# K in two block columns for the scores of a multi-query attention, and one wait for each score bank

## What was changed

`kp` gets a second block column: `[P, 3, 2, S]`. Column 0 has the even heads' K rows (0 to 63) and zeros below, column 1 the odd heads' rows (64 to 127) and zeros above. A product now takes all 128 rows of `qp[b]` at once and two block columns as the moving operand, so that its output is the even head and the odd head side by side in one bank. The banks of a unit now divide its pairs of heads and no longer even from odd; each bank is one mask matmul and then 2 products of 256 columns (`k` % 3 = 0) or 1 of 512, and it waits for its own maximum of the unit before. `shifted_scores` uses one block column for each bank with all 128 rows, and each bank waits for its own exp. `k_low` writes the two columns with two DVE instructions. The larger `kp` lies in tiles 3 and 4 of `w_d` (`KP_J` = 3): they are copied to DRAM behind the other spills, zeroed where needed by POOL, and read back after the last shifted scores. The key-step table that used to be built in `kp` has its own buffer `steps`.

```diff
+    KP_J = SEC[1]
+    spill_d = nc.dram_tensor("down_part", (P, 2 * 2 * D), F32, kind="Internal").ap()
-    kp = place("kp", [P, 3, S], F32R, 4)
+    steps = place("steps", [P, S], F32R, 4)
+    at[0] = wd_at + KP_J * 2 * D * 4
+    kp = place("kp", [P, 3, 2, S], F32R, 4)
...
             for n in (1, 2):
                 part = w_sec[n][:, :, :, :, :].bitcast(F32).rearrange("p a k g n -> p (a k g n)")
                 sp.dma_start(spill[n], part).then_inc(spilled, 16)
+            d_part = w_d[:, KP_J:KP_J + 2, :, :].bitcast(F32).rearrange("p j a n -> p (j a n)")
+            sp.dma_start(spill_d, d_part).then_inc(d_spilled, 16)
             sp.wait_ge(spilled, 32)
...
             sp.wait_ge(a_st, 2 * NU * B)
+            sp.dma_start(d_part, spill_d).then_inc(d_refilled, 16)
             sp.wait_ge(a_pv, NO * B)
...
             pool.wait_ge(spilled, 32)
+            pool.wait_ge(d_spilled, 16)
+            pool.wait_ge(down_ok, NJ + 2)
+            pool.wait_ge(w_zeros, 2)
+            nc.gpsimd.memset(kp[64:128, :, 0, :].bitcast(F32), 0.0).then_inc(k_gaps, 1)
+            pool.wait_ge(k_gaps, 1)
+            nc.gpsimd.memset(kp[0:64, :, 1, :].bitcast(F32), 0.0).then_inc(k_gaps, 1)
             pool.wait_ge(up_ok, NJ + 4)
+            pool.wait_ge(k_gaps, 2)
...
-                h0, heads = (4 * o, 4) if u == 0 else (4 * o + 2 * u - 2, 2)
-                for s in range(2):
-                    dve.wait_ge(a_s, 2 * e + s + 1)
-                    nc.vector.tensor_reduce(nm[:, min(u, 1), 2 * h0 + s:2 * (h0 + heads) + s - 1:2],
-                                            bank[6 + s][:, :].rearrange("p (h n) -> p h n", h=heads),
+                for i in range(2):
+                    h0, rows = (4 * o + 2 * i, 4) if u == 0 else (4 * o + 2 * u - 2 + i, 2)
+                    dve.wait_ge(a_s, 2 * e + i + 1)
+                    nc.vector.tensor_reduce(nm[:, min(u, 1), 2 * h0:2 * h0 + rows],
+                                            bank[6 + i][:, :].rearrange("p (h n) -> p h n", h=rows),
                                             AX_X, ALU.max, negate=True).then_inc(a_max, 1)
...
-                nc.vector.scalar_tensor_tensor(out=kp[:, b % 3, :], in0=two[:, 0, :].bitcast(F32),
-                                               scalar=pmask[:, 0:1], in1=rest, op0=ALU.mult, op1=ALU.add)\
-                    .then_inc(a_kp, 1)
+                for u in range(2):
+                    rows = slice(64 * u, 64 * u + 64)
+                    nc.vector.scalar_tensor_tensor(out=kp[rows, b % 3, u, :], in0=two[rows, 0, :].bitcast(F32),
+                                                   scalar=pmask[rows, 0:1], in1=rest[rows, :],
+                                                   op0=ALU.mult, op1=ALU.add).then_inc(a_kp, 1)
...
+                if s == 2 and j == KP_J:
+                    pe.wait_ge(d_refilled, 16)
...
-                else:
-                    pe.wait_ge(a_max, 2 * (NU * b + k))
-                heads = 4 if u == 0 else 2
-                for s in range(2):
-                    ps = bank[6 + s][:, :].rearrange("p (h n) -> p h n", h=heads)
-                    nc.tensor.matmul(ps[:, :, 4 * P // heads - P:], ident_b[:, :],
-                                     causal[:, :].unsqueeze(1).to_broadcast([P, heads, P]),
+                rows, keys, tile = (4, P, 0) if u == 0 else (2, S, 1)
+                for i in range(2):
+                    if k >= 1:
+                        pe.wait_ge(a_max, 2 * (NU * b + k - 1) + i + 1)
+                    ps = bank[6 + i][:, :].rearrange("p (r n) -> p r n", r=rows)
+                    nc.tensor.matmul(ps[:, :, keys - P:], ident_b[:, :],
+                                     causal[:, :].unsqueeze(1).to_broadcast([P, rows, P]),
                                      start=True, stop=False, skip_group_check=True)
-                for i in range(heads):
-                    for s in range(2):
-                        rows = slice(64 * s, 64 * s + 64)
-                        w = 4 * P // heads
-                        h = 4 * o + i if u == 0 else 4 * o + 2 * u - 2 + i
-                        ins = nc.tensor.matmul(bank[6 + s][:, i * w:(i + 1) * w],
-                                               qp[b][rows, h, min(u, 1) * P:(min(u, 1) + 1) * P],
-                                               kp[rows, b % 3, 0:w], start=False, stop=(i == heads - 1),
+                    for r in range(0, rows, 2):
+                        h = 4 * o + 2 * i + r // 2 if u == 0 else 4 * o + 2 * u - 2 + i
+                        ins = nc.tensor.matmul(ps[:, r:r + 2, :], qp[b][:, h, tile * P:(tile + 1) * P],
+                                               kp[:, b % 3, :, 0:keys], start=False, stop=(r == rows - 2),
                                                skip_group_check=True)
-                        if i == heads - 1:
-                            ins.then_inc(a_s, 1)
+                    ins.then_inc(a_s, 1)
...
-                if e >= 1:
-                    pe.wait_ge(a_exp, 2 * e)
-                else:
+                if e == 0:
                     pe.wait_ge(h_ok, 2 * NJ)
                 heads = 2 if u < 2 else 4
                 for s in range(2):
-                    rows = slice(64 * s, 64 * s + 64)
+                    if e >= 1:
+                        pe.wait_ge(a_exp, 2 * e - 1 + s)
                     if u < 2:
-                        w, q = kp[rows, b % 3, 0:P], qp[b][rows, 4 * o + 2 * u:4 * o + 2 * u + 2, :]
+                        w, q = kp[:, b % 3, s, 0:P], qp[b][:, 4 * o + 2 * u:4 * o + 2 * u + 2, :]
                     else:
-                        w, q = kp[rows, b % 3, P:S], qp[b][rows, 4 * o:4 * o + 4, P:S]
+                        w, q = kp[:, b % 3, s, P:S], qp[b][:, 4 * o:4 * o + 4, P:S]
```

More of the change, by code:

```diff
@@ L93, in macaron_block @@
     w_near = place("w_near", [P, 2, KT, 2, SECW[0]], F32R, 4)
+    wd_at = at[0]
     w_d = place("w_d", [P, NJ, 2, D], F32R, 4)
@@ L165, in macaron_block @@
     assert at[0] <= top, (at[0], top)
+    at[0] = wd_at + KP_J * 2 * D * 4
+    kp = place("kp", [P, 3, 2, S], F32R, 4)
+    assert at[0] <= wd_at + (KP_J + 2) * 2 * D * 4
     at[0] = xt_at
@@ L213, in macaron_block @@
         spilled = sem("tail_spilled")
+        d_spilled = sem("down_tiles_spilled")
+        d_refilled = sem("down_tiles_refilled")
+        k_gaps = sem("k_blocks_zeroed")
         refilled = [sem(f"tile{j}_refilled") for j in range(SEC[1], NJ)]
@@ L407, in _ @@
                 sp.dma_start(slope_rows[s, 4:12].rearrange("r (h q) -> r h q", h=NS),
-                             kp[3:11, 2, :].bitcast(F32).unsqueeze(1).to_broadcast([8, NS, S]))\
+                             steps[3:11, :].bitcast(F32).unsqueeze(1).to_broadcast([8, NS, S]))\
                     .then_inc(slopes_out, 16)
@@ L465, in _ @@
                 sp.dma_start(*split).then_inc(refilled[j - SEC[1]], 16)
+            sp.wait_ge(d_refilled, 16)
             for done in refilled:
@@ L560, in _ @@
                                   slope_in[:, :].unsqueeze(2).to_broadcast([P, NS, S])).then_inc(slopes_wide, 1)
-            steps = kp[:, 2, :]
             st.did(nc.gpsimd.memset(kconst[:, :], 1.0))
@@ L566, in _ @@
             st.wait()
-            nc.gpsimd.affine_select(out=steps, in_=kconst[:, :], compare_op=ALU.is_ge, fill=0.0, base=-2 * STEP - 1,
+            nc.gpsimd.affine_select(out=steps[:, :], in_=kconst[:, :], compare_op=ALU.is_ge, fill=0.0, base=-2 * STEP - 1,
                                     pattern=[[-1, S]], channel_multiplier=STEP).then_inc(steps_ok, 1)
@@ L668, in k_high @@
                 else:
-                    act.wait_ge(a_kp, b)
+                    act.wait_ge(a_kp, 2 * b)
                 nc.scalar.copy(two[:, 0, :], kv_bank(b)[:, 0:S]).then_inc(a_khi, 1)
@@ L683, in max_high @@
                 act.wait_ge(a_mt, b + 1)
-                act.wait_ge(a_kp, min(b + 2, B))
+                act.wait_ge(a_kp, 2 * min(b + 2, B))
                 nc.scalar.copy(two[0:NH, 0, :], bank[6][0:NH, 0:S]).then_inc(a_mhi, 1)
@@ L1120, in k_low @@
                 if b == 0:
+                    dve.wait_ge(k_gaps, 2)
                     dve.wait_ge(k_base, 1)
@@ L1383, in project_q @@
                     if h == 1 and b == 1:
-                        pe.wait_ge(a_kp, b)
+                        pe.wait_ge(a_kp, 2 * b)
                         pe.wait_ge(a_vp, 2 * b)
@@ L1399, in scores @@
                     pe.wait_ge(q_in[b], 16 * 14)
-                    pe.wait_ge(a_kp, b + 1)
+                    pe.wait_ge(a_kp, 2 * b + 2)
                     if b == 0:
@@ L1403, in scores @@
                         pe.wait_ge(a_qlo, 4)
-                        pe.wait_ge(a_kp, 2)
+                        pe.wait_ge(a_kp, 4)
                         pe.wait_ge(a_vp, 4)
@@ L1500, in between @@
                         pe.wait_ge(a_qlo, 6)
-                        pe.wait_ge(a_kp, 3)
+                        pe.wait_ge(a_kp, 6)
                         pe.wait_ge(a_vp, 6)
```

(4 more changed lines are left out.)

## The computation

```python
x = x + 0.5 * ffn(layernorm(x))          # silu(x @ W_gate) * (x @ W_up) @ W_down, 4-bit weights, 1376 inner
x = x + attn(layernorm(x), Wqkv, Wo)
x = x + 0.5 * ffn(layernorm(x))
# attn: 32 heads of 16, all with one K and one V (multi-query)
scores = einsum('bqhd,bkd->bhqk', q, k) * 0.25 + slope[h] * (pos_k - pos_q)   # ALiBi
scores = where(pos_k <= pos_q, scores, -1e30)
attn = einsum('bhqk,bkd->bqhd', softmax(scores), v) @ Wo
```

## Baseline

| | |
|---|---|
| time, median of 3 runs | 633.75 us (633.45 to 634.56) |
| profiled execution | 631.02 us |
| its span from first to last instruction | 629.3 us |
| TensorE busy | 562.5 us, 89% of the span |
| DVE busy | 333.0 us, 53% |
| ACT, POOL busy | 160.1 us, 88.6 us |
| mean granted TensorE clock | 0.957 of full |

### One profiled run, no edit

The page is one execution under the profiler, slowest core; times in us unless marked ns, Lnnn a source line. Parts: engine busy times, 40 slices in busy tenths (PEclk is TensorE's granted clock), DMA queues, the critical chain, the costliest instruction groups (busy, mean ns, idle before and its releaser), DMA issues.

```text
span 629.3 us, 7566 instructions
## 1 busy us (share of the span) xinstructions
PE 562.5 (89%) x2936; PEld 409.1 (65%) x2936; DVE 333.0 (53%) x677; ACT 160.1 (25%) x286; POOL 88.6 (14%) x113
## 2 busy tenths in 40 slices
PE   1399999999999999588988878797999999999997
PEld 1288777788878666355653333344688887888885
DVE  6798999853321445656666667657411154211113
ACT  1342233311121012233433433545111112111110
POOL 5677000000500000112212221221000000000000
PEclk9999999999999999979877967898999999999999
DMA  7489310197167372006580000000690000100001
GB/s 212 150 251 305 88 48 31 46 322 299 22 117 163 53 83 33 5 1 141 99 133 2 5 1 2 5 1 1 181 335 2 0 2 0 68 1 1 0 1 67
DMA packets 40268, 51.52 MB, mean 82 GB/s; under 512 B 10701, under 2 KB 28215, under 8 KB 39833
## 3 DMA queue, kind: packets, MB, share of 16 engines
q1 hardware_dynamic: 35392, 40.13, 25.6%
q0 software_dynamic: 2656, 10.57, 5.1%
q10 hardware_dynamic: 2184, 0.35, 0.4%
HBM read 35.82 MB, written 15.02 MB: 81 GB/s over the span
## 4 chain that ended last, share of the span: by engine, by line
PE 57%; DVE 10%; ACT 2%; issue 2%; ACTq 1%; DMA 0%
PE bank L1338 25%; PE bank L1356 12%; DVE nm L1100 4%; PE bank L1421 4%; PE bank L1388 4%; PE bank L1413 3%; PE bank L1467 3%; PE bank L1453 2%; PE bank L1487 1%; PE bank L1308 1%; PE bank L1478 1%; DVE den L1156 1%; PE bank L1369 1%; DVE x L943 1%; PE bank L1373 1%
## 5 line engine op out<-in xcount | busy, mean ns | idle before, releaser
L1356 PE MATMUL bank<-w_d,hs 128*128 128x512 f32 (+1 forms) x528 | 129.2, 394 | 2.2 <-DVE hs L934 1.3
L928 DVE TENSOR_TENSOR hf<-sil,bank 128x512 f32<-128x512 f32 (+1 forms) x44 | 30.1, 684 | 162.0 <-PE bank L1338 161.8
L1356 PEld LDWEIGHTS bank<-w_d,hs 128*128 128x128 f32 (+1 forms) x528 | 98.0, 188 | 26.1 <-issue 3.4
L1338 PE MATMUL bank<-xt,w_far 128*128 128x512 f32 (+1 forms) x384 | 92.5, 394 | 0.0
L1338 PE MATMUL bank<-xt,w_mid 128*128 128x512 f32 x384 | 90.1, 390 | 0.0
L1100 DVE TENSOR_REDUCE nm<-bank 128x2 f32<-128x512 f32 (+1 forms) x96 | 61.7, 684 | 49.0 <-PE bank L1421 48.4
L1338 PEld LDWEIGHTS bank<-xt,w_mid 128*128 128x128 f32 x384 | 72.0, 188 | 14.9
L1338 PEld LDWEIGHTS bank<-xt,w_far 128*128 128x128 f32 (+1 forms) x384 | 69.3, 181 | 18.2
L1338 PE MATMUL bank<-xt,w_near 128*128 128x512 f32 x288 | 71.2, 404 | 9.8 <-DVE w_near L897 9.4
L1338 PEld LDWEIGHTS bank<-xt,w_near 128*128 128x128 f32 x288 | 55.2, 194 | 23.0 <-issue 10.8
L647 ACT ACTIVATE sil<-bank 128x512 f32<-128x512 f32 (+1 forms) x44 | 26.3, 597 | 135.4 <-PE bank L1338 135.3
(11 more groups left out here) (147 smaller groups left out, 584.5 us busy)
## 6 DMA issues: line engine op xcount, KB each, us to landing
gate_up_part<-w_mid SPq DMA_DIRECT2D x1, 4096.0 KB, 15.0
q_rows<-qst SPq DMA_DIRECT2D x16, 256.0 KB, 5.4
w_mid<-gate_up_part SPq DMA_DIRECT2D x4, 1024.0 KB, 8.6
gate_up_part<-w_far SPq DMA_DIRECT2D x1, 3840.0 KB, 23.7
qp_a<-q_rows SPq DMA_DIRECT2D x24, 128.0 KB, 4.4
w_far<-gate_up_part SPq DMA_DIRECT2D x3, 1024.0 KB, 10.1
raw_d<-in_L_ffn_qweight_down SPq DMA_DIRECT2D x10, 256.0 KB, 3.3
x<-in_L_attn_hidden_states SPq DMA_DIRECT2D x8, 256.0 KB, 4.8
```

The costliest lines, as they stand in the source:

```text
L928: nc.vector.tensor_tensor(hf[0:jw(jt(s, p)), n % 2, :], sil[0:jw(jt(s, p)), n % 2, :], up_ps[0:jw(jt(s, p)), :], ALU.mult).then_inc(h_ok, 1)
L1338: ins = nc.tensor.matmul(ps[0:jw(j), :], w_gu(a, k, gu, j), xt[:, b, k, :], start=(k == 0 and q == 0), stop=(k == KT - 1 and q == 2))
L1356: ins = nc.tensor.matmul(acc[t][:, :], hs[0:jw(j), n % 2, a, t * P:(t + 1) * P], w_d[0:jw(j), j, b, :], start=(p == 0 and q == 0), stop=(p ...
```

## Measured

Change in run time: -3.5%.

The changed kernel takes 610.1 us (median of 4 runs, 608.76 to 613.03) against 633.6 us (4 runs) of the kernel before in the same measurement: ratio 0.965, 95% interval 0.961 to 0.970. In a second measurement it took 608.74 against 630.14, ratio 0.966 (0.962 to 0.970). Forecast were 611.2 and a range of 602 to 622. The span of the profiled execution fell from 629.3 to 608.7 us.

A forecast was written before the change was run, and what follows sets the result against it. It took waits passed between TensorE and DVE to bound the batch loop, and TensorE pass 1. Terms of -3.8, -3.7, -13.6, -3.2 and +1.8 gave -22.5 us, from 633.75 to 611.2 us, range 602 to 622.

The forecast's parts named there:

- Products over 128 rows: Units between dense blocks: without changes between 64 and 128 rows, 0.76 us of TensorE's stream instead of 1.03.
- rival C: Doubled columns are paid and the half microsecond per unit stays, from operand changes or waits; 648.6 us, chance 0.07.
- The 14 units: Pass 1, 12 units of batch 0 and two of batch 1: 0.27 us less each, 3.8 us in all.
- Shifted scores: Each step's pair of shifted score matmuls: 0.45 us of TensorE's stream instead of 0.58, taken as -0.15.
- Batches 1 and 2: Loop over these batches: with own waits DVE hardly stands and becomes the bound; 13.6 us less.
- A: Rival: the clock stays low and TensorE becomes the bound, losing half of 11.2 us; 616.8 us, chance 0.15.
- B: Rival: the denser stream keeps full clock, helping batch 3's values and batch 0's first steps; 605 us, chance 0.14.
- E: Rival: DVE's other waits replace those for scores, so half of 13.6 us is kept; 618 us, chance 0.12.
- Batch 0 and batch 3: Batch 0's steps 3.7 us less from cheaper matmuls; batch 3 3.2 us less, mainly from separate exp waits.
- k_low: Two DVE instructions instead of one: +0.45 us each of four times, +1.8 us in all.
- The room for kp: Spilling, zeroing and reading back part of w_d costs nothing; POOL starts at about 157.5 with 2 us of reserve.
- D: Rival: the moved buffer delays something, by a late spill or a w_d refill; 615 us, chance 0.04.

The follow-up runs named there:

- own_waits_64: The kernel before, 64-row matmuls kept but in a row without pairs, each bank with its own waits; ratio 0.997 (0.993 to 1.001).
- the filler: The kernel before plus three unread mask matmuls ahead of the wait for the maxima in 16 units of batches 1 and 2; 627.24 us, ratio 0.994.
- joint_exp: The changed kernel with only the wait for both exps put back; 611.82 us, ratio 0.968 (0.960 to 0.975).
- joint_both: The changed kernel with units again waiting for both maxima and steps for both exps; 616.07 us, ratio 0.976 (0.968 to 0.983).
- units_64: The changed kernel with its units put back to 64-row products in pairs behind both maxima; 628.06 us, ratio 0.996 (0.994 to 0.999).

## Review

### Why the prediction was right

The total, its sign and the bound after the change (DVE) were right. By its steps:

- *Products over 128 rows.* Right: 0.76 forecast for a unit between blocks, 0.80 measured, against 1.03. The changes between 64 and 128 rows were the half microsecond. By the columns a unit costs 0.53 us with pairs side by side and 0.76 without. With two changes it took 0.50 more than the 0.53, with four (own_waits_64, no pairs) 0.84 more than the 0.76, with none 0.04 more: an estimate of 0.21 to 0.25 us for a change. Masks in bf16 stand in all three forms, so rival C, that the half microsecond is the change of operands, falls. The 14 units gave 2.8 us, not 3.8. The Trainium skill (TensorEngine Tiling, Key Properties) says that changing the tiling mode drains TensorE, and these three prices agree; here they outweigh the up to 2x of row tiling that the same page gives.
- *Shifted scores.* Eight projection matmuls and a pair took 2.36 from pair to pair (305.60 to 307.96 us before), and 2.19 after (302.28 to 304.47): -0.17, forecast -0.15.
- *Batches 1 and 2.* This is the term that came out near in size (13.2 with one `k_low`, 15.5 measured) with a cause that was in part wrong. I put 12.1 of its 13.6 us on the own waits. They are worth 4.8 us. The step that failed is the reading of the 11.9 us for three steps as turns of 2.21 and DVE work at one clock: part of it was time at 1.2 GHz. A turn of the kernel before inside the very three steps that I measured, at 1.2 GHz (in the stretch of clock 0.50 of the earlier trace rows):

```profile
366.40 1.29 DVE L1100 TENSOR_REDUCE nm<-bank 128x4 f32<-128x512 f32 x2 [1.39 <-PE bank L1421]
...
369.11 1.29 DVE L1100 TENSOR_REDUCE nm<-bank 128x2 f32<-128x512 f32 x2 [1.43 <-PE bank L1421]
```

It takes 2.71 us, with DVE idle for 1.43; the one of the earlier trace rows, at 2.4 GHz, takes 2.21 with 0.92, and that was the one I read. In the three steps 8.0 of 11.9 us were at 1.2 GHz. From the earlier trace rows, (1 - 0.86) x 2 x 47.2 and (1 - 0.81) x 2 x 44.5 are 13 and 17 us at half clock. I named the clock only as a risk (A) and as an extra of 6 us outside these batches (B). It was a part of the main term: the filler's 1.7 us of 3.9 in three steps. B came in, but in the batches where I had not counted it; in batch 0 the time at 1.2 GHz stayed at 13.7 us, and in batch 3 it fell from 10.2 to 6.8. A did not come: the clock rose. Its mechanism is real, as batch 1 of own_waits_64 shows. E fell: DVE waits 2.3 us for scores ahead of the maxima.
- *Batch 0 and batch 3* were forecast too large by 1.2 and 1.5 us. In batch 3 I put 2.2 of 3.2 us on the own exps' waits; joint_exp shows 0.5, and the code of before took 33.7 us there when its clock was that of after, 0.2 more than the changed kernel's 33.5. Two of the steps waited for the exp alone: ACT's idleness of 0.87 and 0.93 us ahead of them fell to 0.15 and 0.16, but what comes next did not move up by as much.
- *k_low.* Each second instruction starts 0.50 us behind the first (forecast 0.45), and it is in the chain of waits twice ahead of the first unit: from the projection matmul at 167.60 to the first mask it is 39.3 us, 38.3 before (at 167.29).
- *The room for kp.* Right: POOL's first memset started at 157.89 us (forecast 157.5), each took 0.73, and the widening of the slopes began at 161.63 with 2.2 us to spare. The way back was issued at 413.05, 12.5 us ahead of the first old refill. D fell.

That the sum met the median to 1.1 us is partly luck. The profile's span fell by 20.6 us, not by 22.5: batches 1 and 2 gave 2.3 us more than forecast, pass 1, batch 0 and batch 3 each 1.0 to 1.5 less. And I had kept the 2.7 us between the profiled execution and the median; after the change that distance was -0.35 us (610.45 and 610.1). In batches 1 and 2 the waits were taken at 2.5 times what they gave, and the clock at nothing.

### What to carry to other kernels

Before a loop of waits is priced from its timeline, read the granted clock over the same stretch and price a turn at each level; a loop that leaves TensorE idle may pay twice. Matmuls of half the rows side by side are cheap in columns but dear where they stand alone between matmuls of all rows; padding with zeros to 128 rows can be the faster form. And a finer wait has to be judged together with the matmul form that it needs and with the clock: over the whole kernel the waits alone gave nothing, though they shortened a turn from 2.21 to 1.52 us where the clock was full; in batches 1 and 2 the form, with the clock that came with it, gave two thirds, and then the waits the rest.

### What the runs showed of the hardware

- 48 matmuls of masks, added to an idle TensorE, made the kernel faster (0.994): batch 1 went from a clock of 0.86 to 1.00. The Trainium skill's rule that activity releases the throttle (TensorE: Matmul & The Clock Gate, Part 1) agrees with this pair of runs.
- A busy share by itself does not tell the level: 7.91 of 10 us busy went with 1.2 GHz, 4.86 of 6.7 with 2.4. At 1.2 GHz the same work keeps TensorE busy for longer, as the turns of 2.71 and 2.21 us show.
- The block columns alone (joint_both) held the full clock in both batches, as the changed kernel did. 128-row shifted scores alone (units_64) raised it only to 0.89 and 0.88. Why the form holds the clock, by more columns or by shorter idle times, no run here parts.
- A DVE instruction on 64 partitions took as long as one on 128: 0.47 to 0.49 us for 256 columns in pass 1, where the kernel before had 0.47.
